# The modulation as a prologue of the transformer's program, and constant rows laid out in four copies

## The edit

The modulation program is emptied, and its work becomes a prologue of the transformer's program. All sixteen batches have tiles of their own, views of the probability tiles that the transformer doesn't write until its first step's exponentials, and each is worked in place. x is loaded in four parts of 2, 2, 4 and 8 batches, with one transfer of the modulation's rows for each part. The normalisation moves from VectorE to ScalarE (scale and bias of an activation). SyncE, VectorE and GpSimd do the first batches (one, three and three) ahead of the pipeline and the rest behind its first iteration; ScalarE does all sixteen ahead of it. The constant rows `q_rows` and the new `later_rows` are held in four copies, so that the transfers of each step read them without a broadcast.

```diff
+EARLY = 3
+PARTS = ((0, 2), (2, 4), (4, 8), (8, 16))
+
+
+def part_of(b):
+
+    return next(i for i, (first, end) in enumerate(PARTS) if first <= b < end)
...
-        q_rows = sb("q_rows", [2 + CAUSAL_ROWS, T], BF16)
+        q_rows = sb("q_rows", [2 + CAUSAL_ROWS, PAIRS // 2, T], BF16)
+        later_rows = sb("later_rows", [CAUSAL_ROWS, PAIRS // 2, T], BF16)
...
+        held = [flat(PT[0])[:, i * TB * D:(i + 1) * TB * D] for i in range(8)] + [flat(PT[1])[:, i * TB * D:(i + 1) * TB * D] for i in range(6)] \
+            + [flat(PT[2])[:, i * TB * D:(i + 1) * TB * D] for i in range(2)]
+        h0 = [v.rearrange("p (t d) -> p t d", d=D) for v in held[0:NB]]
+        wmod = flat(PT[2])[:, 2 * TB * D:2 * TB * D + NM]
+        mod = flat(PT[3])[0:NB, 0:NM].rearrange("b (c d) -> b c d", d=D)
+        gate_abs = flat(PT[2])[0:NB, 2 * TB * D + NM:2 * TB * D + NM + 2 * D].rearrange("b (i d) -> b i d", d=D)
+        gate_sign = flat(PT[3])[0:NB, NM:NM + 2 * D].rearrange("b (i d) -> b i d", d=D)
...
+        def run(table, one, after_first=None):
 
             for it in range(FIRST, NSTEP + AFTER):
                 for head, i, off in table:
                     if 0 <= it + off < NSTEP:
                         one(head, i, it + off)
+                if after_first and it == FIRST:
+                    after_first()
...
+            def load(i):
+                for b in range(*PARTS[i]):
+                    if b < NB:
+                        sp.dma_start(h0[b], io["x"][b].rearrange("(t p) d -> p t d", p=P)).then_inc(x0_in[i], 16)
+
+            def load_rows(i):
+                part = slice(PARTS[i][0], min(PARTS[i][1], NB))
+                sp.dma_start(rows[:, part, :], io["mod"][part, 0:2 * D].partition_broadcast(P)).then_inc(rows_in[i], 16)
+
+            def modulate(b):
+                sp.wait_ge(h0_done, b + 1)
+                sp.dma_start(xs[b].rearrange("p (t d) -> p t d", d=D), h0[b]).then_inc(h_out[b], 16)
+
+            sp.dma_start(cT[:, :], io["cT"]).then_inc(c_in, 16)
+            sp.dma_start(wmod, io["wmod"]).then_inc(c_in, 16)
+            for i in range(2):
+                load(i)
+            sp.dma_start(ident[:, :], id_d).then_inc(const_in, 16)
+            sp.dma_start(identb[:, :], idb_d).then_inc(const_in, 16)
+            sp.wait_ge(mod_done, 1)
+            sp.dma_start(io["mod"], mod.rearrange("b c d -> b (c d)")).then_inc(mod_out, 16)
             for e in range(2):
                 top = HALF * e
                 for p in range(2):
                     sp.dma_start(QS[p][top + M_ROW:top + ALIBI_END, :, :], qc_d[2:5].rearrange("r (m e) t -> e r m t", e=2)[e]).then_inc(const_in, 16)
                     sp.dma_start(KS[p][top + M_ROW:top + ALIBI_END, :, :], kc_d[2:5].rearrange("r (m e) t -> e r m t", e=2)[e]).then_inc(const_in, 16)
                     sp.dma_start(KS[p][top + ALIBI_END:top + EXP_ROWS, :, :], kc_d[0:2].rearrange("r (m e) t -> e r m t", e=2)[e]).then_inc(const_in, 16)
-                    sp.dma_start(KS[p][top + EXP_ROWS:top + HALF, :, :], causal_rows(2, PAIRS)).then_inc(const_in, 16)
-            sp.dma_start(ident[:, :], id_d).then_inc(const_in, 16)
-            sp.dma_start(identb[:, :], idb_d).then_inc(const_in, 16)
+            sp.wait_ge(mod_out, 16)
+            for i in range(len(PARTS)):
+                if i >= 2:
+                    load(i)
+                load_rows(i)
+            sp.wait_ge(consts_init, 1)
+            sp.wait_ge(causal_init, 1)
+            sp.dma_start(q_rows[2:2 + CAUSAL_ROWS, :, :], causal_rows(0, PAIRS // 2)).then_inc(const_in, 16)
+            sp.dma_start(later_rows[:, :, :], causal_rows(1, PAIRS // 2)).then_inc(const_in, 16)
+            for e in range(2):
+                for p in range(2):
+                    sp.dma_start(KS[p][HALF * e + EXP_ROWS:HALF * (e + 1), :, :], causal_rows(2, PAIRS)).then_inc(const_in, 16)
+            modulate(0)
...
-                                     causal_rows(1, PAIRS // 2)).then_inc(max_in[i][p], 16)
+                                     later_rows[:, :, :]).then_inc(max_in[i][p], 16)
...
-                        sp.dma_start(QS[p][HALF * e + ALIBI_END:HALF * (e + 1), ms, :],
-                                     q_rows[:, :].unsqueeze(1).to_broadcast([2 + CAUSAL_ROWS, PAIRS // 2, T])).then_inc(stack_in[i][p], 16)
+                        sp.dma_start(QS[p][HALF * e + ALIBI_END:HALF * (e + 1), ms, :], q_rows[:, :, :]).then_inc(stack_in[i][p], 16)
...
+            def modulate_rest():
+                for b in range(1, NB):
+                    modulate(b)
+
+            run(SP_ORDER, one, modulate_rest)
...
+            def modulate(b):
+                act.wait_ge(nb0_done, b + 1)
+                for t in range(TB):
+                    last = nc.scalar.activation(h0[b][:, t, :], h0[b][:, t, :], ACT.Identity, bias=nb0[:, b, t:t + 1], scale=rs0[:, b, t:t + 1])
+                last.then_inc(xh0_done, 1)
...
+                if n == 0 and t == 0 and e == 0:
+                    for b in range(NB):
+                        act.wait_ge(h_out[b], 16)
+                    act.wait_ge(mod_out, 16)
...
+            for b in range(NB):
+                modulate(b)
             run(ACT_ORDER, one)
...
+            def scale(b):
+                dve.wait_ge(xh0_done, b + 1)
+                dve.wait_ge(rows_in[part_of(b)], 16)
+                nc.vector.tensor_tensor(h0[b], h0[b], rows[:, b:b + 1, D:2 * D].to_broadcast([P, TB, D]), ALU.mult).then_inc(scaled0, 1)
+
+            def modulate(b):
+                if b + 1 < NB:
+                    statistics(b + 1)
+                dve.wait_ge(pow0, b + 1)
+                nc.vector.scalar_tensor_tensor(out=nb0[:, b, :], in0=mv0[:, b, :, 0], scalar=-1.0, in1=rs0[:, b, :], op0=ALU.mult, op1=ALU.mult).then_inc(nb0_done, 1)
+                if b > 0:
+                    scale(b - 1)
+
+            def modulate_rest():
+                for b in range(EARLY, NB):
+                    modulate(b)
+                scale(NB - 1)
+
+            def statistics(b):
+                first, end = PARTS[part_of(b)]
+                dve.wait_ge(x0_in[part_of(b)], 16 * (min(end, NB) - first))
+                stats(h0[b], st0, mv0[:, b, :, :], var0)
...
+            statistics(0)
+            for b in range(EARLY):
+                modulate(b)
+            run(DVE_ORDER, one, modulate_rest)
...
+            def shift(b):
+                pool.wait_ge(scaled0, b + 1)
+                nc.gpsimd.tensor_tensor(h0[b], h0[b], rows[:, b:b + 1, 0:D].to_broadcast([P, TB, D]), ALU.add).then_inc(h0_done, 1)
+
+            def modulate(b):
+                if b + 1 < NB:
+                    inverse_root(b + 1)
+                if b > 0:
+                    shift(b - 1)
+
+            def modulate_rest():
+                for b in range(EARLY, NB):
+                    modulate(b)
+                shift(NB - 1)
+
+            def inverse_root(b):
+                pool.wait_ge(var0, b + 1)
+                nc.gpsimd.tensor_tensor(rs0[:, b, :], mv0[:, b, :, 1], nhalf[:, :], ALU.pow).then_inc(pow0, 1)
...
+            inverse_root(0)
+            for b in range(EARLY):
+                modulate(b)
+            run(POOL_ORDER, one, modulate_rest)
```

More of the change, by code:

```diff
@@ L139, in transformer_program @@
     scr = [io["scr0"], io["scr1"]]
+    NM = 6 * D
     with ExitStack() as ctx:
@@ L195, in transformer_program, with flat @@
         xo = two("xo", [P, TB, D])
+        cT = sb("cT", [P, NB])
+        scT = sb("scT", [P, NB])
+        rows = sb("mod_rows", [P, NB, 2 * D])
+        st0 = sb("st0", [P, TB, 6])
+        mv0 = sb("mv0", [P, NB, TB, 2])
+        rs0 = sb("rs0", [P, NB, TB])
+        nb0 = sb("nb0", [P, NB, TB])
+        def flat(tile):
+            return tile[:, :, :, :].rearrange("p u a t -> p (u a t)")
+        held = [flat(PT[0])[:, i * TB * D:(i + 1) * TB * D] for i in range(8)] + [flat(PT[1])[:, i * TB * D:(i + 1) * TB * D] for i in range(6)] \
[5 more added lines that the diff above has]
+        gate_sign = flat(PT[3])[0:NB, NM:NM + 2 * D].rearrange("b (i d) -> b i d", d=D)
         ident = sb("ident", [P, P])
@@ L221, in transformer_program @@
         xb_done, x1b_done = sem("xb_done"), sem("x1b_done")
+        c_in, silu_done, mod_ready, mod_done, mod_out = (sem(n) for n in ("c_in", "silu_done", "mod_ready", "mod_done", "mod_out"))
+        x0_in, rows_in, h_out = sems("x0_in", 4), sems("rows_in", 4), sems("h_out", NB)
+        var0, pow0, nb0_done, xh0_done, scaled0, h0_done = (sem(n) for n in ("var0", "pow0", "nb0_done", "xh0_done", "scaled0", "h0_done"))
         vp_init, consts_init, causal_init = sem("vp_init"), sem("consts_init"), sem("causal_init")
@@ L249, in work_bank_free @@
                 index -= WORK_BANKS
-        def run(table, one):
+        def run(table, one, after_first=None):
             for it in range(FIRST, NSTEP + AFTER):
@@ L256, in run, with stream_in @@
                         one(head, i, it + off)
+                if after_first and it == FIRST:
```

(107 more changed lines are left out.)

## The program it belongs to

```python
x = L0_attn_x
mod = (_silu(L0_c) @ L0_wmod).reshape(L0_c.shape[0], 6, 1, -1)
sa, ca, ga, sb, cb, gb = (mod[:, 0], mod[:, 1], mod[:, 2], mod[:, 3], mod[:, 4], mod[:, 5])
ga = (2 * (ga >= 0) - 1) * jnp.maximum(jnp.abs(ga), 0.25)
gb = (2 * (gb >= 0) - 1) * jnp.maximum(jnp.abs(gb), 0.25)
h = _layernorm(x, axis=-1) * (1 + ca) + sa
x = x + ga * _L0_attn_ref(h, ...)      # 4 layers: causal attention with ALiBi, then GELU feed-forward
h = _layernorm(x, axis=-1) * (1 + cb) + sb
x = x + gb * _L0_ffn_ref(h, ...)       # top-2 of 8 experts
```

## Where the time went without the edit

| | before |
|---|---|
| time, median of 3 (lowest to highest) | 3239.64 us (3229.28 to 3243.74) |
| profiled execution, its own time | 3232.16 us |
| span of the profile | 3230.4 us |
| PE busy | 2970.0 us (92%) |
| PEld busy | 1641.9 us (51%) |
| VectorE (DVE) busy | 2612.4 us (81%) |
| ScalarE (ACT) busy | 2393.7 us (74%) |
| GpSimd (POOL) busy | 1692.1 us (52%) |
| packets of the DMA engines | 311249, 328.25 MB |

### Its profile

How to read it: one execution, slowest core, us unless ns; L and a number is a source line. 1 busy time by engine, 2 the same in 40 slices (tenths; PEclk the granted TensorE clock), 3 DMA queues, 4 the chain that set the end, 5 groups by cost and what they waited for, 6 DMA issues and landing times. The chain is left out here.

```text
span 3230.4 us, 91932 instructions
## 1 busy us (share of the span) xinstructions
PE 2970.0 (92%) x30724; PEld 1641.9 (51%) x30724; DVE 2612.4 (81%) x7224; ACT 2393.7 (74%) x4721; POOL 1692.1 (52%) x3124
## 2 busy tenths in 40 slices
PE   0279999999999999999999999999999985999999
PEld 0134555555555555555555555555555544777776
DVE  6288888888888888888888888888888833777776
ACT  0168888898898889888889898998888872333333
POOL 4346666666666666666666666666666531101010
PEclk9999999999999999999999999999999997999999
DMA  4334444444444444444444444444444412101010
GB/s 136 76 83 116 125 120 117 117 121 120 117 115 118 125 133 123 119 117 121 121 116 115 121 126 128 122 121 117 120 122 116 106 51 63 40 26 39 26 39 11
DMA packets 311249, 328.25 MB, mean 102 GB/s; under 512 B 52127, under 2 KB 273298, under 8 KB 310818
## 3 DMA queue, kind: packets, MB, share of 16 engines
q1 hardware_dynamic: 310818, 322.76, 36.8%
HBM read 219.41 MB, written 75.55 MB: 91 GB/s over the span
## 5 line engine op out<-in xcount | busy, mean ns | idle before, releaser
L466 ACT ACTIVATE probsT<-scoresT 128x512 f32<-128x512 f32 (+2 forms) x3072 | 1448.0, 527 | 263.6 <-PE scoresT L358 211.4
L556 DVE TENSOR_REDUCE nmax_before<-work 128x1 f32<-128x384 f32 (+2 forms) x1792 | 1007.3, 608 | 75.4 <-PE work L391 62.9
L374 PE MATMUL pv<-probsT,v_padded 128*32 128x512 f32 (+3 forms) x8192 | 740.9, 444 | 3.5 <-POOL probsT L646 3.3
L556 DVE TENSOR_REDUCE nmax<-work 128x4 f32<-128x512 f32 x1024 | 657.9, 684 | 63.9 <-PE work L391 56.5
L646 POOL TENSOR_SCALAR_AFFINE_SELECT probsT<-probsT 128x512 f32<-128x512 f32 x1024 | 641.1, 626 | 0.0
L391 PE MATMUL work<-k_stack,q_stack 64*128 64x128 bf16 (+3 forms) x7168 | 530.2, 244 | 61.1 <-DMA k_stack<-parts_dram 36.5
L391 PEld LDWEIGHTS work<-k_stack,q_stack 64*128 64x128 bf16 (+1 forms) x7168 | 255.3, 95 | 455.5 <-issue 178.7
L644 POOL TENSOR_TENSOR words<-words 1x1 f32<-1x1 f32 x1024 | 187.2, 183 | 535.7 <-ACT probsT L466 534.3
L354 PE MATMUL scoresT<-q_stack,k_stack 64*128 64x128 bf16 x4096 | 396.1, 222 | 9.6 <-ACT probsT L466 9.1
L358 PE MATMUL scoresT<-q_stack,k_stack 53*128 53x384 bf16 (+2 forms) x3072 | 400.3, 272 | 0.0
L354 PEld LDWEIGHTS scoresT<-q_stack,k_stack 64*128 64x128 bf16 x4096 | 184.4, 94 | 330.4 <-ACT probsT L466 223.6
(11 more groups left out here) (134 smaller groups left out, 3811.8 us busy)
## 6 DMA issues: line engine op xcount, KB each, us to landing
parts_dram<-parts SPq DMA_DIRECT2D x128, 384.0 KB, 3.3
w_of<-wof_dram SPq DMA_DIRECT2D x64, 707.0 KB, 4.8
q_stack<-parts_dram SPq DMA_DIRECT2D x256, 96.0 KB
k_stack<-parts_dram SPq DMA_DIRECT2D x256, 96.0 KB
x_ln<-residual_stream SPq DMA_DIRECT2D x64, 256.0 KB, 5.9
q_stack<-parts_dram SPq DMA_DIRECT2D x256, 64.0 KB
k_stack<-parts_dram SPq DMA_DIRECT2D x256, 64.0 KB
x_res<-residual_stream SPq DMA_DIRECT2D x64, 256.0 KB, 2.8
```

The source lines that it names most:

```text
L374: last = nc.tensor.matmul(PV[32 * a:32 * a + 32, j * P:T], Vp[p][:, j, 4 * r + a, :], PT[j][:, r % 2, a, :], start=(s in (0, 12)), stop=(s ...
L466: nc.scalar.activation(to, scores, ACT.Exp).then_inc(exp_done, 1)
L556: nc.vector.tensor_reduce(to, work_bank("M", t, n, e)[:, 0:count * width].rearrange("p (m c) -> p m c", m=count), AX.X, ALU.max, negate=Tr ...
```

## A guess before measuring

PE was taken to bound the kernel from about 200 us on, but nothing at the start. From 3239.6 us, 33 for the prologue and 12 for refill waits were taken off: 3195 us, range 3174 to 3215.

## Measured

The edit saved 0.73% of the run time.

The changed kernel takes 3216.09 us in the median (3206.54 to 3229.63, 8 runs), the kernel before in the same comparison 3240.81 us (3229.28 to 3244.1). The ratio of the comparison (an estimate of its own, not the quotient of the two medians) is 0.9927, 95% interval 0.991 to 0.9944: 24 us faster (0.0073 x 3240.8), where 45 were forecast.

A forecast was written before the change was run, and what follows sets the result against it.

The forecast's parts named there:

- Where the prologue's gain comes from: Start of kernel: constants built while first inputs fly, not after the modulation program; some 33 us saved, all on the path.
- The size of the prologue: Start of kernel: first normalised input (xh) ready at 82 us instead of 115.6, some 33 us saved.
- thirteen batches: Prologue after batch 0 returns: each engine works through the other thirteen; GpSimd needs 2.34 us each, with waits about 2.6.
- tail: Prologue, in the sum for the first xh: 3 us added after the thirteen batches, before 3.15 us for xh.
- the return of batch 0: Prologue, SP queue: 34 transfers, estimated 22 us of issuing, bring batch 0 back as x_ln at 37 to 45 us, say 42.
- The issue of the constant rows: Steady refills: two q_rows transfers of 0.90 us, issued like a plain 0.37 us one; refill ends about 1 us earlier.
- What an earlier refill is worth: Steady part: about 1 us of lead against a mean wait of 0.67 us saves 12 of PE's 24.2 us refill waits.

## Looking back

### Why the prediction was wrong

The direction was right and the size was not: 3216.09 us against a forecast of 3195, just outside its range of 3174 to 3215. The main cause of the measured gain is the prologue: the first step's normalised input is ready at 89.85 us instead of 115.64, and these 25.8 us arrive at the end, 24 of them by the ratio. With the prologue alone the ratio to the kernel before was 0.9925, as with the whole change (0.9927); with the four copies alone it was 1.0003. The forecast saved 45 us, 33 by the prologue and 12 by the four copies, and measured were 24. Twelve of the missing 21 us are the four copies, which gave nothing, and 7 are the prologue, whose first normalised input came 25.8 us earlier and not 33; the rest is within the scatter.

**Where the prologue's gain comes from (right).** Before, 39.1 us lay between the end of the last shift (76.57 us) and the first normalised input (115.64 us): another program's start, the building of the constants, 19 transfers of constants, a load. After it is 3.1 us (86.71 to 89.85), as constants and loads run beside the modulation. The modulation itself ends 10.1 us later than before, so 25.8 remain. The forecast had both halves, and that this part passes to the end about one to one: in the two profiles the maxima of the first and of the last step both started 26 us earlier.

**The size of the prologue (a term mis-sized, 82 us forecast, 89.85 measured).** The forecast added up 42 us until batch 0 is back from DRAM as x_ln, thirteen batches of 2.6 us, 3 us of tail and 3.15 us of normalising. Of the 7.9 us that were missing, 4.2 are the return of batch 0: the statistics on its x_ln began at 46.22 us and not at 42. The estimate gave the SP queue 22 us for the 34 transfers between the store of the modulation's rows and the store of batch 0; they took 27.6 (from 11.07 to 38.68). The twelve small constants took 9.1 of them, and eight loads of x 6.63 at a time when the DMA engines were busy throughout (348 GB/s from 25 to 38 us); that the queue was held up by the data in flight is the likely reason, which no run separates. Batch 0 had been ready since 26.08 us, so its return was set by its place in the queue.

Another 2.6 us are the batches: 2.80 us each and not 2.6. GpSimd is busy all of it, and its pow takes 1.46 us there against 1.08 before. Its neighbours show why: VectorE's multiply with two inputs (54.84 to 55.52 us) runs at the start of that pow (54.94), and VectorE's 128x4 add took 0.83 us instead of 0.17 and ended at 54.86, with GpSimd's shift, which ended at 54.83. The Trainium skill, "SBUF — State Buffer", section "Who interferes with whom", says that the two engines share a port pair, that it is held for a whole instruction, and that whoever issues second waits; this trace agrees. The last 1.1 us are the tail.

The forecast counted the return of batch 0 and did not say that VectorE and GpSimd stand idle for it. They did, for 19.3 us in one wait, since their lists put the first step's statistics ahead of the remaining batches. With all sixteen batches worked through by these two engines ahead of the pipeline's first iteration, the first maxima started at 101.8 instead of 118.7 us and the kernel took 3202.84 us.

**The issue of the constant rows (wrong).** The step said that a row of the four copies is one run, and that its transfer would therefore be issued as fast as a plain one of 0.37 us. The rows did become one run, and 18535 packets fewer went out, but the issue took 0.84 us in the median instead of 0.91: a refill's issuing ended some 0.1 us earlier (2 x 0.07), not 1 us. The fault was to lay the difference between two unlike transfers to their runs; the runs are worth 0.07 us of it. The Trainium skill, "DMA: Bandwidth & Descriptors", section "Anatomy of one DMA — SWDGE (gpsimd) path", calls descriptor generation small and says that many can be emitted before the added cost shows. It says so of transfers that GpSimd issues; SyncE's issues here point the same way, as a quarter of the runs took 0.07 us off.

**What an earlier refill is worth (too high, exact size open).** The forecast gave 12 us of PE's 24.2 us of refill waits to 1 us of lead. With 1.7 us of lead intended for the first refill, by two transfers issued in a gap of the queue, these waits fell from 22.1 to 9.7 us, but other waits of PE rose by 7.8 us, and the kernel took 3211.31 us, not told apart from the 3216.09. By the sum of PE's waits an estimate for the term is some 5 us even with the lead; the runs leave room for no gain at all, and rule out 12 us only narrowly. The fall to 9.7 us itself is beyond the scatter: profiles of kernels with the four copies had refill waits of 22.1, 29.0 and 30.7 us, those with the broadcast 24.2 and 33.1.

### What to carry to other kernels

This prologue, which hides another program's constants and loads, was worth the time by which the first pipeline step started earlier (25.8 us, 24 measured): find that step's first instruction in both traces and subtract. Check such a sum against medians, as single profiles of this kernel's steady stretch differ by up to 18 us. In such a prologue look for in-order lists that put an instruction with a round trip through DRAM ahead of work that is ready; here that cost 17 us of start. Look also for a store that is ready and stands behind later loads in its queue: batch 0 was ready at 26.08 us and its store issued at 38.68. What an earlier place would give was not run. Before a layout of rows is changed for a queue's sake, find a transfer of the same partitions and the same memory with the other layout and take its issue time; and count a wait as gained only after asking which wait comes next.

### What was not expected of the hardware

The issue time of a transfer hardly followed its number of runs: 0.91 us with 13 rows of four runs and 0.84 us with 13 rows of one run, both within SBUF. Other transfers took 0.37 us (128 rows from DRAM), 1.28 us for three together (24, 16 and 8 rows from DRAM), and 0.65 and 0.72 us (two and three rows from DRAM). Neither the number of rows nor the bytes put these in order, and what does is not shown.

The order of the SP queue was far tighter than PE's waits suggest. Issuing a refill of 7 us ahead of the loads of w_of and x_ln made the kernel 12.4% slower than without it (3615.92 us against 3216.09), though PE waited for neither of them before.

PE's granted clock during the fill differed from profile to profile and cost nothing that shows. Windows of the kernel before and after at the same stage, 25 us apart (length; busy us of PE, PEld, VectorE, ScalarE, GpSimd with their instructions; granted clock; DMA share; GB/s), first before:

```profile
170.00:190.00 20.00, 10.63 (x100) 4.84 (x103) 18.18 (x43) 8.41 (x15) 6.51 (x11) 1.00 0.23 58
```

and after:

```profile
145.00:165.00 20.00, 10.84 (x97) 4.58 (x97) 17.03 (x41) 6.69 (x12) 7.82 (x13) 0.50 0.24 57
```

and of the kernel before with only the rows in four copies, whose start is that of the kernel before:

```profile
170.00:190.00 20.00, 10.63 (x100) 4.89 (x103) 18.01 (x43) 8.24 (x15) 6.34 (x11) 0.50 0.24 57
```

The first and the last of the three are the same stage at 2.4 and at 1.2 GHz: 100 matmuls in both, and 18.18 and 18.01 of 20 us busy on VectorE, the busier engine. The time from the first maxima to GpSimd's first xb, over the fill, was 100.2 us before, 100.7 after and 100.8 with the layout alone. PE had idled for some 10 us ahead of its first maxima in all three. So the low clock is not an effect of the prologue.
